# Six transformer layers as straight code instead of a loop over layers, weight parts by DMA, and a reordered first part

## The diff under test

The loop over layers becomes Python's, so that each layer is code of its own and only the inner loop over steps is left (10 steps of straight code in each layer on ScalarE and GpSimd, 5 on the others). The next layer's weights are rounded and subtracted one chunk a step in steps 4 to 9 of a layer, written to DRAM, and read back into `w_hi` and `w_lo` chunk by chunk at the layer's end. In the first part, centring x goes from VectorE to GpSimd, the context's sums and means go behind the gates, the bias products go ahead of the scan, further dummy products (`warm`) stand in TensorE's order, and one product of 512 columns for each half in `weight_rows` becomes 16 products of 64x64.

```diff
+        w_cut = sb("w_cut", [128, 512], F32R)
+        w_parts = nc.dram_tensor("w_parts", (2, 6, 128, 512), F32, kind="Internal").ap()
...
+            def put_parts(L):
+                for i in range(6):
+                    sl = slice(WCOL[i], WCOL[i] + 512)
+                    sp.wait_ge(hi_cut, 6 * L + i + 1)
+                    if L > 0:
+                        sp.wait_ge(w_in[i], 32 * L)
+                    sp.dma_start(w_parts[0, i], w_cut[:].bitcast(F32)).then_inc(hi_put, 16)
+                    sp.wait_ge(lo_cut, 6 * L + i + 1)
+                    sp.dma_start(w_parts[1, i], w_raw[:, sl]).then_inc(lo_put, 16)
...
+            def get_parts(L):
+                for u in range(6):
+                    sl = slice(WCOL[u], WCOL[u] + 512)
+                    sp.wait_ge(qkv_mm, 6 * NTILE * L + 6 * NTILE - 5 + u)
+                    sp.dma_start(w_hi[:, sl].bitcast(F32), w_parts[0, u]).then_inc(w_in[u], 16)
+                    sp.dma_start(w_lo[:, sl].bitcast(F32), w_parts[1, u]).then_inc(w_in[u], 16)
...
# GpSimd's step (ScalarE's likewise: six split_hi_at go, one cut_hi_at comes)
-                split_lo_at(q, 2, L, 3)
-                split_lo_at(q, 2, L, 2)
-                split_lo_at(q, 2, L, 4)
-                split_lo_at(q, 2, L, 5)
-                split_lo_at(q, 1, L, 0)
-                split_lo_at(q, 1, L, 1)
+                cut_lo_at(q, L, cut)      # one chunk in each of steps 4 to 9
...
-            for q in range(3):
-                step(q, q, 0)
-            with pool.Fori(3, NQUAD) as q:
-                step(q, q, 0)
-            with pool.Fori(1, DEPTH) as L:
-                for q in range(3):
-                    step(NQUAD * L + q, q, L)
-                with pool.Fori(3, NQUAD) as q:
+            for L in range(DEPTH):
+                for q in range(10):
+                    step(NQUAD * L + q, q, L, L < DEPTH - 1)
+                with pool.Fori(10, NQUAD) as q:
                     step(NQUAD * L + q, q, L)
...
# weight_rows
-                for h in range(2):
-                    chosen = ident[:, 64 * h + 8 * u:64 * h + 8 * u + 8].unsqueeze(2).broadcast_to([128, 8, 64])
-                    mm(TP[h][:, :], gro[:, 3, :], chosen, start=False, stop=True, skip_group_check=True)
                 for c in range(8):
                     for k in range(2):
                         for b in range(2):
                             r, o = 64 * k + 8 * u + c, c * 64
+                            mm(TP[k][HALVES[b], o:o + 64], gro[HALVES[k], 3, 64 * b:64 * b + 64],
+                               ident[HALVES[k], r:r + 1].broadcast_to([64, 64]), start=False, stop=True, skip_group_check=True)
                             last = mm(TP[k][HALVES[b], o:o + 64], ident[HALVES[k], r:r + 1].broadcast_to([64, 64]),
...
# TensorE, first part
-            warm(10)
-            for u in range(UNITS + 3):
+            warm(10, T0)
+            for u in range(UNITS + 4):
...
+                if u == UNITS:
+                    pe.wait_ge(ct_kept, UNITS)
+                if u in (UNITS, UNITS + 1):
+                    bias_products(2 * (u - UNITS), 2 * (u - UNITS) + 2)
...
+                if u == UNITS + 2:
+                    bias_products(4, 5)
...
-            bias_products(0, 2)
...
-            bias_products(2, 3)
+            bias_products(5, DEPTH)
...
+                if i >= UNITS - 2:
+                    pe.wait_ge(g_exp, UNITS)
+                    warm(6, TP[1])
                 mixed_values(i)
...
-            bias_products(3, DEPTH)
+            warm(6)
             x1_transposes(UNITS - 1)
...
# VectorE, first part
-                    x_centre(u)
-                if unit(u - 1):
-                    c_sum_of(u - 1)
...
+                if u > UNITS:
+                    c_sum_of(2 * (u - UNITS - 1))
+                    c_sum_of(2 * (u - UNITS - 1) + 1)
```

More of the change, by code:

```diff
@@ L35 @@
 NEWTON = 9
+FIRST_CUT = 4
 PAIRS = DEPTH * NQUAD
@@ L110, in transformer_program @@
         rot_base = sb("rot_base", [128, 4 * DH])
-        scales = sb("scales", [128, DEPTH, 4, DH])
+        scales = sb("scales", [128, DEPTH, 2, DH])
         tabs = sb("tabs", [128, 4 * DH])
@@ L176, in transformer_program @@
         x1_bank = [TP[0]] * 5 + [LAST_X1] * 3
-        shift_sums = SC[1][:, 448:448 + 6 * DEPTH]
+        shift_sums = QKV[1][:, 448:448 + 6 * DEPTH]
         xlT = [xT[:, u * 512:(u + 1) * 512] for u in range(UNITS)]
@@ L187, in transformer_program @@
         stat16 = [tiny[:, 536 + 16 * k:552 + 16 * k] for k in range(8)]
-        c_sum, c_mean, h_size, h_rate = stat16[0:2], stat16[2:4], stat16[4:6], stat16[6:8]
+        h_size, h_rate = stat16[4:6], stat16[6:8]
+        c_means = nwt[:].rearrange("p a n -> p (a n)")[:, 0:16 * UNITS]
         w1_all = [w1_raw[:]] + [flat_pt[:, 528 + 682 * k:528 + 682 * (k + 1)] for k in range(2)]
@@ L230, in transformer_program @@
         wlo_done, tabs_ready, vec_ready = sem("wlo_done"), sem("tabs_ready"), sem("vec_ready")
+        hi_cut, lo_cut, hi_put, lo_put = sem("hi_cut"), sem("lo_cut"), sem("hi_put"), sem("lo_put")
+        w_in = [sem(f"w_in{u}") for u in range(6)]
         ld_bias, bias_mm, gain_ready, w1_ready = sem("ld_bias"), sem("bias_mm"), sem("gain_ready"), sem("w1_ready")
@@ L243, in mid, with four @@
             return ap.unsqueeze(1).broadcast_to([ap.shape[0], n, ap.shape[1]])
+        def four(t):
+            return t[:].rearrange("p (k v n) -> p k v n", k=2, v=2)
         def g3(ap, n):
@@ L294, in local, with later @@
             return (q - d) % NQUAD if isinstance(q, int) else q - d
-        def chained(L):
-            return not isinstance(L, int) or L == DEPTH
+        def later(L):
+            return L > 0
         def free(eng, users):
@@ L331, in _ @@
                 rep = src.partition_broadcast(128)
-                sp.dma_start(scales[:, :, 2 * k, :], rep).then_inc(ld_tab, 16)
-                sp.dma_start(scales[:, :, 2 * k + 1, :], rep).then_inc(ld_tab, 16)
+                sp.dma_start(scales[:, :, k, :], rep).then_inc(ld_tab, 16)
             sp.dma_start(w_raw[:], wqkv[0]).then_inc(ld_wqkv, 16)
@@ L336, in _ @@
             sp.dma_start(w2_s[:], w2[0]).then_inc(ld_w2, 16)
[L337 to L341, removed]
+            def put_parts(L):
[7 more added lines that the diff above has]
+                    sp.dma_start(w_parts[1, i], w_raw[:, sl]).then_inc(lo_put, 16)
+                sp.wait_ge(hi_put, 96 * L + 96)
+                sp.wait_ge(lo_put, 96 * L + 96)
@@ L343, in _, with next_layer @@
+            def get_parts(L):
[4 more added lines that the diff above has]
+                    sp.dma_start(w_lo[:, sl].bitcast(F32), w_parts[1, u]).then_inc(w_in[u], 16)
+            def next_layer(L):
                 sp.wait_ge(wo_mm, NQUAD * L + NQUAD)
-                sp.dma_start(wo_s[:], wo[bass.ds(L + 1, 1)].rearrange("o p k n -> (o p) k n")).then_inc(ld_wo, 16)
+                sp.dma_start(wo_s[:], wo[L + 1]).then_inc(ld_wo, 16)
@@ L346, in _ @@
                 sp.wait_ge(vec_ready, L + 1)
                 sp.wait_ge(w1_ready, L + 1)
-                sp.dma_start(w1_raw[:], w1[bass.ds(L + 1, 1)].rearrange("o p n -> (o p) n")).then_inc(ld_w1, 16)
+                sp.dma_start(w1_raw[:], w1[L + 1]).then_inc(ld_w1, 16)
                 sp.wait_ge(w2_mm, NQUAD * L + NQUAD)
-                sp.dma_start(w2_s[:], w2[bass.ds(L + 1, 1)].rearrange("o p k n -> (o p) k n")).then_inc(ld_w2, 16)
+                sp.dma_start(w2_s[:], w2[L + 1]).then_inc(ld_w2, 16)
@@ L351, in _ @@
+            sp.wait_ge(whi_done, 6)
+            sp.wait_ge(wlo_done, 6)
+            sp.dma_start(w_raw[:], wqkv[1]).then_inc(ld_wqkv, 16)
+            for L in range(DEPTH - 1):
+                put_parts(L)
+                if L < DEPTH - 2:
+                    sp.dma_start(w_raw[:], wqkv[L + 2]).then_inc(ld_wqkv, 16)
+                get_parts(L)
+                next_layer(L)
             ov = out.rearrange("(p t) d -> t p d", t=TOK)
@@ L370, in _, with x_centre @@
                               pattern=[[-1, 128]], channel_multiplier=1).then_inc(const_made, 1)
+            def x_centre(u):
+                if not unit(u):
+                    return
+                pool.wait_ge(x_meaned, u + 1)
+                since(pool, xt_mm, u - 1)
+                gps.tensor_tensor(g3(x_cent[u % 2], D), g3(xtok[:, tiles(u)], D), bc(x_mean[u % 2], D),
+                                  ALU.subtract).then_inc(x_centred, 1)
             def centre_values(u):
                 pool.wait_ge(c_meaned, u + 1)
-                gps.tensor_tensor(vst[:, 16 * u:16 * u + 16, 0:XD], g3(ctok[:, tiles(u)], XD), bc(c_mean[u % 2], XD),
+                gps.tensor_tensor(vst[:, 16 * u:16 * u + 16, 0:XD], g3(ctok[:, tiles(u)], XD), bc(c_means[:, 16 * u:16 * u + 16], XD),
                                   ALU.subtract).then_inc(c_centred, 1)
@@ L413, in normalise_x1, with split_lo @@
                                   ALU.mult).then_inc(y_normed, 1)
-            def split_lo(L, i):
```

(159 more changed lines are left out.)

## The computation

```python
x = x + xattn(layernorm(x), ctx, ctx, igate, fgate, outnorm)   # 4 heads, S = 64
#   D[s,t] = exp(cs[s] - cs[t] + ig[t] - max), causal;  C = q k^T / sqrt(32) * D
#   h = (C / max(|sum C|, exp(-max))) v, then a norm over each head's 32 numbers
def ffn(x):                                                    # x = x + ffn(layernorm(x))
    for i in range(6):
        t = shift_tokens(x)
        q, k, v = split(t @ Wqkv[i])                           # 128 -> 3 * 1024
        q, k = rotary(l2norm(q) * q_scale[i]), rotary(l2norm(k) * k_scale[i])
        x = local_attention(q, k, v) @ Wo[i] + x               # window of 32, softmax
        t = shift_tokens(x)
        a, g = split(layernorm(t, ln_g[i], ln_b[i]) @ W1[i] + b1[i])   # 128 -> 2 * 341
        x = (a * gelu(g)) @ W2[i] + b2[i] + x
    return x
```

## Baseline

| what | value |
|---|---|
| time, median of 3 | 2908.06 us |
| the profiled execution, its own time | 2906.13 us |
| its span | 2904.3 us |
| busy: TensorE, VectorE, GpSimd, ScalarE | 2803.0, 2644.7, 2361.8, 2307.3 us |
| the stretch 612 to 640 us, steps in the loop: TensorE, VectorE, GpSimd, ScalarE busy | 27.98, 26.73, 23.66, 23.32 of 28 us |
| the stretch 0 to 200 us: TensorE busy, VectorE busy | 160.22, 127.38 us |
| granted clock in 110 to 120, 120 to 130, 130 to 140, 140 to 150 us | 0.64, 0.51, 0.66, 0.50 |
| `w_lo` subtraction on GpSimd, 128x512, first part | 1.27 us each |
| the first output product (line 808) starts | 199.2 us |

### Profiler output for the unedited kernel

How to read it: one execution, slowest core, us unless ns; L and a number is a source line. 1 busy time by engine, 2 the same in 40 slices (tenths; PEclk the granted TensorE clock), 3 DMA queues, 4 the chain that set the end, 5 groups by cost and what they waited for, 6 DMA issues and landing times.

```text
span 2904.3 us, 106555 instructions
## 1 busy us (share of the span) xinstructions
PE 2803.0 (97%) x38735; PEld 2284.4 (79%) x38735; DVE 2644.7 (91%) x3955; ACT 2307.3 (79%) x4230; POOL 2361.8 (81%) x2207
## 2 busy tenths in 40 slices
PE   7889999999999999999999999999999999999998
PEld 3668888788888878888878888878888877888886
DVE  5589999999999999999999999989999999999995
ACT  3467888878888878888788888878888888888885
POOL 2678888888888888888888888888888888888883
PEclk8799999999999999999999999999999999999999
DMA  4000000000000000000000000000000000000001
GB/s 134 24 2 2 0 0 0 0 14 27 1 0 0 0 14 27 1 0 0 0 2 21 20 0 0 0 1 14 27 1 0 0 1 14 5 1 0 0 0 30
DMA packets 21369, 27.88 MB, mean 10 GB/s; under 512 B 4896, under 2 KB 18208, under 8 KB 20384
## 3 DMA queue, kind: packets, MB, share of 16 engines
q1 hardware_dynamic: 21152, 24.99, 2.7%
HBM read 22.89 MB, written 2.10 MB: 9 GB/s over the span
## 4 chain that ended last, share of the span: by engine, by line
PE 88%; issue 4%; DVE 4%; ACT 2%; POOL 2%; POOLq 0%; DVEq 0%; ACTq 0%
PE o L808 11%; PE s L764 7%; PE o L795 7%; PE o L747 6%; PE p L747 5%; PE s L777 5%; PE p L837 5%; PE p L673 5%; PE p L674 4%; PE p L675 4%; PE p L850 4%; PE s L837 3%; PE o L673 2%; PE o L674 2%; PE o L675 2%
## 5 line engine op out<-in xcount | busy, mean ns | idle before, releaser
L444 POOL TENSOR_TENSOR arena<-arena 128x512 f32<-128x512 f32 x768 | 974.8, 1286 | 56.5 <-POOL xs_lo L432 43.6
L453 POOL TENSOR_TENSOR arena<-arena,rinv 128x512 f32<-128x512 f32 x768 | 777.8, 1044 | 188.9 <-DVE rinv L1532 188.9
L1467 DVE TENSOR_REDUCE ss<-sq 128x8 f32<-128x512 f32 x768 | 498.5, 669 | 0.5 <-ACT sq L1094 0.5
L462 POOL TENSOR_TENSOR es<-es,sinv 128x1024 f32<-128x1024 f32 x192 | 365.2, 1902 | 115.3 <-DVE sinv L1573 108.0
L1122 ACT ACTIVATE es<-es 128x1024 f32<-128x1024 f32 x192 | 203.5, 1060 | 247.5 <-DVE es L1556 242.3
L808 PE MATMUL o<-oT,wo_s 128*128 128x256 f32 x1536 | 357.1, 385 | 0.0
L1480 DVE TENSOR_TENSOR arena<-p,tabs 128x1024 f32<-128x1024 f32 x288 | 350.2, 1216 | 7.1 <-ACT sq L1094 6.1
L1480 DVE TENSOR_TENSOR arena<-o,tabs 128x1024 f32<-128x1024 f32 x288 | 350.5, 1217 | 2.8 <-ACT sq L1094 2.2
L808 PEld LDWEIGHTS o<-oT,wo_s 128*128 128x128 f32 x1536 | 284.0, 190 | 41.2
L1547 DVE TENSOR_REDUCE smax<-s 128x16 f32<-128x1024 f32 x192 | 229.5, 1196 | 75.1 <-PE s L764 75.0
L673 PE MATMUL p<-w_hi,xs_hi 128*128 128x512 f32 x576 | 289.5, 503 | 1.8 <-ACT vt L1103 1.0
(11 more groups left out here) (235 smaller groups left out, 6809.0 us busy)
## 6 DMA issues: line engine op xcount, KB each, us to landing
w_raw<-in_wqkv SPq DMA_DIRECT2D x6, 1536.0 KB, 6.9
wo_s<-in_wo SPq DMA_DIRECT2D x6, 512.0 KB, 3.7
out_x<-xtok SPq DMA_DIRECT2D x8, 256.0 KB, 2.5
w_raw<-in_w SPq DMA_DIRECT2D x6, 341.0 KB, 4.0
xtok<-in_x SPq DMA_DIRECT2D x3, 512.0 KB, 7.1
arena<-in_ctx SPq DMA_DIRECT2D x3, 512.0 KB, 7.2
w_s<-in_w SPq DMA_DIRECT2D x6, 192.0 KB, 3.5
oT<-in_w SPq DMA_DIRECT2D x3, 341.0 KB, 5.6
```

Source lines behind the costliest of these rows:

```text
L444: gps.tensor_tensor(total, cosine, sine[:, :, ::-1, :], ALU.add).then_inc(add_done, 1)
L453: gps.tensor_tensor(g3(ad[:, c, :], DH), g3(ad[:, c, :], DH), bc(rinv[:, 8 * c:8 * c + 8], DH), ALU.mult).then_inc(rv_done, 1)
L462: gps.tensor_tensor(g3(es[:, a, :], S), g3(es[:, a, :], S), bc(sinv[:, a, :], S), ALU.mult).then_inc(pn_ready, 1)
L1467: v.tensor_reduce(ss[:, 8 * c:8 * c + 8], g3(sq[:, u, :], DH), AX_X, ALU.add).then_inc(ss_red, 1)
```

## On the chip

Change in run time: +1.7%.

| kernel | median | ratio to before, 95% interval |
|---|---|---|
| before | 2908.37 us | |
| changed | 2957.28 us (2955.05 to 2963.65) | 1.0171 [1.0153, 1.0188] |

The change makes the kernel slower by 49 us, 1.7%, with the whole interval above 1. The page of the changed kernel (time of the profiled execution 2957.73 us), parts 1 and 5: engine, busy time, share; then the groups with busy time, mean length and the idle time just before.

A forecast was written before the change was run, and what follows sets the result against it. TensorE was taken to set the pace inside a layer, one output product every 28.02 us, with openings costing about 6.3 us more. The sum was 2908 - 20 (openings) - 12 (first part) = 2876 us, range 2858 to 2896.

The forecast's parts named there:

- the rounding and subtraction in six steps of a layer: Layer steps: one added copy and subtraction, about 1.3 us, against GpSimd's about 4 us idle in 28; charged nothing.
- a delayed hand-over: ScalarE to GpSimd: normalised scores 1.2 us late in 30 steps, straight-code fetch no faster; about 2925 us; slower 0.07.
- The openings of the layers: Five layer starts, each about 6.3 us extra; moving splits and dropping the long branch back gains about 5 x 4 = 20 us.
- the table and vector work, the scaling of W1 and the loop's exit: At each layer opening: work on VectorE and the inner loop's exit that stay after the change, put at 2 us.
- The first part: Before the layers: norm stage 6 us, bias products 4 us, small products with higher clock 2 us; 12 us gained.
- The norm stage: First part: repeat falls from 4.62 to about 3.8 us without centring and context sums, 8 x 0.8 = 6 us.
- the 6.63 us of bias products: First part's chain at 138 us: they give way to dummy products of perhaps 2.6 us, gaining 4 us.
- The small products: First part: 32 replace two wide products of 0.86 us a unit at nearly equal cost; 2 us together with higher clock.

## Review

### Why the prediction was wrong

The main cause of the measured outcome is one wait. While the next layer's weights are rounded, ScalarE's copy of a chunk stands at the head of its step and needs the one buffer that GpSimd's subtraction of the chunk before still reads; it stands still for 5.9 us each time (9.4 us where it waits for the chunk's store), and five steps of a layer take 160.3 instead of about 140 us. With a second buffer and nothing else changed the kernel took 2858.4 instead of 2957.3 us; with one buffer and the copy some 14 us later in the step, 18.7 us ahead of its subtraction, it took 2860.9 us.

- **That the rounding and subtraction in six steps of a layer cost nothing: wrong, and it decided the sign.** I compared the added work (0.6 us on ScalarE, 1.3 us on GpSimd) with the engines' idle time and charged nothing. The work was indeed free: five such steps took 139.5 us with it (two buffers) and 139.3 us in a kernel without it. The order was not: the same chunk's copy and subtraction lie 32.6 us apart, more than a step of 28.0 us, and the next copy needs the buffer after 28. This could be counted in advance: ScalarE works off step q early, GpSimd the same step q more than a period later, and the buffer's life was longer than the period. I named a delayed hand-over as the way to a slower kernel, with 1.2 us in each of 30 steps and 2925 us in all; the wait was 98.9 us over 25 steps, 4.0 us each, and it began with ScalarE standing still at a full buffer; the normalised scores came late only behind that.
- **The openings of the layers give back 4 us each, 20 in all: right in kind, too small.** With the wait gone the four whole layers between the openings by the branch take 446.8 us (1476.94 - 1030.18) against 455.7, 9 us each. An opening fell from 34.3 to 28.3 us, 6 us, not 4; the table and vector work, the scaling of W1 and the loop's exit, which I left in at 2 us, cost 0.35. One of the five openings, the first, had cost only 4.0 us and not 6.3, as no branch led back to it (31.97 us; now 28.35). With the splits left in the opening and the layers as straight code, every opening took 32.0: 2.3 us of the 6 went with the branch back and 3.7 with the splits. The other 3 us a layer I had not in the sum: about 1 in the step ahead of the opening, 1.3 in the inner loop's steps (28.16 before, 28.00 after), the rest in the steps behind the opening.
- **The first part gives 12 us: too large.** The first output product came at 191.5 instead of 199.2 us, 7.7 us, and between 188.5 and 193.5 us in the other traces with this first part, so 6 to 11. The norm stage, put at 6 us, brought nothing: the units' gate weights start at 56.65 us where they started at 56.85. TensorE's gate products came at one unit in 3.2 us at first where they had come in 4.62, and the last of them started 4.6 us earlier (44.06 instead of 48.67), but behind them the chain now has 1.3 us of bias products and 2.4 us of the context's sums ahead of the scan, and one pair of scans took 1.8 us where it had taken 0.5. The gain lies behind the gate weights: in the changed kernel the 6.63 us of bias products are gone from the chain and no dummy products stand there in their place. The small products, which I took as even, can give up to 6.0 us: so much earlier the first output product came with them alone, in the kernel before. There the two wide products had taken 1.05 + 0.86 us of a unit's chain, a unit's stretch fell from 3.01 to 2.56 us, and 2.9 us of the 6.0 came from the clock: the bias products took 3.73 us at a granted clock of 0.82 to 0.84 instead of 6.63 us at 0.50 to 0.66. How much of the 7.7 us is theirs isn't shown, as the eight starts of the gate weights span 47.9 us in the changed kernel, 47.3 before, and 45.4 with the small products alone.
- **The sum.** By the traces, from the output products' starts: 2906.1 - 5.7 (first part) - 22.0 (layers shorter with straight code in place of the outer loop) - 19.1 (layers shorter again with the splits out of the opening) = 2859.3 us, which is the kernel with two buffers; + 98.9 for the wait gives 2958, measured 2957.3. The layers gave 41 us where I had forecast 20, and the one term that I had left at nothing was larger than all the gains together.

The page "Trainium Kernel Development and Optimization" of the Trainium skill, section Best Practices, says "Double-buffer for performance: Overlap DMA with compute". Here the buffer's users are ScalarE, GpSimd and a store to DRAM, and the runs show the same for it: a second one of 2 KB a partition was worth 98.9 us, though only 4 of the 25 waits ended with the store and 21 with GpSimd's subtraction. They also show that a second one is not needed where the writer can be moved, 2860.9 us with one.

Open: why the inner loop's steps took 28.16 us before in the layers of the outer loop (28.02 in the first layer) and 28.00 after. The kernel before with only the small products, which touch nothing in the loop, showed 28.01 us there as well and was 4 us faster behind the first part, so this part of the gain need not belong to the straight code, and about 4 of the 22 us may be such a difference of placement. It wasn't tried apart.

### What to carry to other kernels

Work that fits an engine's idle time is free only if what it waits for is done when its turn comes: for a buffer that two software-pipelined engines share, write down when each touches it in its own step and compare the distance (here 32.6 us) with the period (28.0 us). If it is longer, take a second buffer or put the writer behind the release; don't put the waiting instruction ahead of the work that others need. And a list of DMA issues is in order too: here a store that stood behind the load of W2 was issued 35 us after its copy.

### What the runs showed of the hardware

- 64 products of 64x64 in float32 that go to four quarters of the array started 40 ns apart though each is 229 to 243 ns long, so 32 of them in place of two products of 512 columns saved 0.45 us a unit (2.56 against 3.01 us). The Trainium skill's page "TensorEngine Tiling (Array Packing)", section Key Properties, says that tiles operate independently; the trace agrees with 2.56 us for the 64.
- Going back to the head of the outer loop's long body cost about 2.3 us each time at the opening (34.3 us for one entered by the branch, 32.0 for one entered in a straight line), and about 1 us in the step ahead of it. Six layers of straight code showed no cost of their own: their inner steps took 28.00 us.
- Some 31 MB more of traffic to and from DRAM (58.90 against 27.88 MB in all, 19 GB/s read and written over the span) left almost no trace in the steps: the five steps that hold the stores took 139.46 us with it and 139.32 us without.
